# Window attention of a perceiver block: four buffers for the difference vectors, GpSimd three units ahead, and the doubling copies shared between SyncE's and ScalarE's queue

## The edit

`vectors` gets four slots (`apart_points` keeps two), and GpSimd makes the vectors of unit m+3 ahead of normalising unit m. The waits before a slot is written again are thus those of the unit four back. Of the four doubling copies of a unit SyncE begins two in layer 1 and three in layer 2; ScalarE begins the others, at the head of its pass over the unit two back.

```diff
-VSLOTS, HSLOTS, TSLOTS = 2, 2, 2
+VSLOTS, ASLOTS, HSLOTS, TSLOTS = 4, 2, 2, 2
+AHEAD = 3
...
         def apart_at(n, point):
-            return (n % VSLOTS) * APART + point * BLK + 2 * WIN
+            return (n % ASLOTS) * APART + point * BLK + 2 * WIN
...
             if n >= VSLOTS:
                 before = n - VSLOTS
                 engine.wait_ge(scores_ready, before + 1)
+                engine.wait_ge(apart_ready, before + 1)
                 engine.wait_ge(twice_in[before % TSLOTS], 64 * (before // TSLOTS + 1))
...
+        SP_COPIES = 2 if layer == 0 else 3
+
+        def double_one(engine, n, copy):
+
+            heads, part = divmod(copy, 2)
+            engine.dma_start(twice[64 * part:64 * part + 64, n % TSLOTS, heads, :],
+                             vectors[64 * heads:64 * heads + 64, n % VSLOTS, :]).then_inc(twice_in[n % TSLOTS], 16)
...
                 if n >= TSLOTS:
                     sp.wait_ge(mapped_done, MAPS * (n - TSLOTS + 1))
-                for heads in range(2):
-                    rows = slice(64 * heads, 64 * heads + 64)
-                    for part in range(2):
-                        sp.dma_start(twice[64 * part:64 * part + 64, n % TSLOTS, heads, :], vectors[rows, n % VSLOTS, :])\
-                            .then_inc(twice_in[n % TSLOTS], 16)
+                for copy in range(SP_COPIES):
+                    double_one(sp, n, copy)
...
-            for n in range(2):
+            for n in range(AHEAD):
                 make_vectors(pool, gp, n)
...
             for m in range(NUNITS):
-                if m + 2 < NUNITS:
-                    pool.wait_ge(apart_ready, m + 1)
-                    make_vectors(pool, gp, m + 2)
+                if m + AHEAD < NUNITS:
+                    make_vectors(pool, gp, m + AHEAD)
...
+            def double_heads(n):
+                act.wait_ge(vectors_ready, n + 1)
+                if n >= TSLOTS:
+                    act.wait_ge(mapped_done, MAPS * (n - TSLOTS + 1))
+                for copy in range(SP_COPIES, 4):
+                    double_one(act, n, copy)
+
+            double_heads(0)
+            double_heads(1)
...
             for n in range(NUNITS):
+                if n + 2 < NUNITS:
+                    double_heads(n + 2)
                 copy_probsT(n, 0)
                 copy_probsT(n, 1)
...
-"apart_points", [P, VSLOTS * APART]
+"apart_points", [P, ASLOTS * APART]
```

More of the change, by code:

```diff
@@ L1585, in program @@
         setup_constants(nc, g)
-        with nc.sbuf_tensor("vectors", [P, VSLOTS, UNIT * WIN], F16) as vectors,              nc.sbuf_tensor("apart_points", [P, VSLOTS * APART], F16) as apart,              nc.sbuf_tensor("by_head", [P, HSLOTS, HEADS, UNIT * WIN], F16) as by_head,              nc.sbuf_tensor("twice", [P, TSLOTS, 2, UNIT * WIN], F16) as twice,              nc.sbuf_tensor("w_undo", [P, 1], F32) as w_undo,              nc.sbuf_tensor("b_scaled", [P, 1], F32) as b_scaled,              nc.sbuf_tensor("zeros", [P, 512], F16) as zeros:
+        with nc.sbuf_tensor("vectors", [P, VSLOTS, UNIT * WIN], F16) as vectors,              nc.sbuf_tensor("apart_points", [P, ASLOTS * APART], F16) as apart,              nc.sbuf_tensor("by_head", [P, HSLOTS, HEADS, UNIT * WIN], F16) as by_head,              nc.sbuf_tensor("twice", [P, TSLOTS, 2, UNIT * WIN], F16) as twice,              nc.sbuf_tensor("w_undo", [P, 1], F32) as w_undo,              nc.sbuf_tensor("b_scaled", [P, 1], F32) as b_scaled,              nc.sbuf_tensor("zeros", [P, 512], F16) as zeros:
             g["w_undo"], g["b_scaled"] = w_undo, b_scaled
```

## The program it belongs to

```python
center = feats[:, :, None, :]                                   # (B, N, 1, C)
for inds in inds_list:                                          # 4 sorted orders, windows of K = 10
    neigh = gather(feats, inds)
    gf = concatenate([broadcast_to(center, (B, N, k, C)), neigh - center], axis=-1)
...
x16 = x.astype(float16).astype(float32)
qh = x16.reshape(B * N, k, nheads, headdim)
scores = einsum('bihd,bjhd->bhij', qh, qh) / sqrt(headdim)
attn = softmax(scores, axis=-1)
out = einsum('bhij,bjhd->bihd', attn, qh).reshape(B * N, k, total)
fused = out @ W_lin.T + b_lin
```

## Baseline

| | |
|---|---|
| median of three runs | 2397.47 us |
| profiled execution | 2396.77 us |
| its span | 2394.6 us |
| TensorE matmul busy | 1339.6 us (56%) |
| VectorE busy | 1181.2 us (49%) |
| GpSimd busy | 781.6 us (33%) |
| ScalarE busy | 658.8 us (28%) |
| idle of GpSimd before `vectors` (L671), mostly on DMA `twice<-vectors` | 883.8 us |
| idle of TensorE before `ps_mapped` (L850), mostly on DMA `twice<-vectors` | 392.4 us |
| issue to landing, `twice<-vectors` / `by_head<-vectors` | 2.3 us / 2.0 us |

### One profiled run, no edit

The page is one execution under the profiler, slowest core; times in us unless marked ns, Lnnn a source line. Parts: engine busy times, 40 slices in busy tenths (PEclk is TensorE's granted clock), DMA queues, the critical chain, the costliest instruction groups (busy, mean ns, idle before and its releaser), DMA issues. The chain is left out here.

```text
span 2394.6 us, 135738 instructions
## 1 busy us (share of the span) xinstructions
PE 1339.6 (56%) x62417; PEld 1011.8 (42%) x62417; DVE 1181.2 (49%) x2801; ACT 658.8 (28%) x1244; POOL 781.6 (33%) x608
## 2 busy tenths in 40 slices
PE   4000755555555556555374666666666666612599
PEld 3000324444444445445223555555555555502244
DVE  6997744344444444444564454444544544545210
ACT  6100112222222222222122443444444444300100
POOL 2000014444444444444002444444444444325000
PEclk8555876767766776677796888888888888855799
DMA  6001423333333333333342333333333333242100
GB/s 215 20 0 23 101 75 79 88 86 86 83 92 87 86 88 81 95 79 90 84 91 66 85 89 82 94 86 84 92 81 92 89 82 86 59 139 57 36 0 18
DMA packets 130838, 188.27 MB, mean 79 GB/s; under 512 B 26000, under 2 KB 117616, under 8 KB 130736
## 3 DMA queue, kind: packets, MB, share of 16 engines
q1 hardware_dynamic: 127424, 173.55, 30.7%
q0 software_dynamic: 2896, 13.11, 1.7%
q10 hardware_dynamic: 416, 0.46, 0.1%
HBM read 49.72 MB, written 7.41 MB: 24 GB/s over the span
## 5 line engine op out<-in xcount | busy, mean ns | idle before, releaser
L945 DVE COPY apart_points<-vectors 128x960 f16<-128x960 f16 x176 | 210.4, 1196 | 836.9 <-POOL vectors L671 747.1
L671 POOL TENSOR_TENSOR vectors<-sorted_rows,centre 128x960 f16<-128x960 f32 x176 | 333.0, 1892 | 883.8 <-DMA twice<-vectors 856.5
L850 PE MATMUL ps_mapped<-w_near,twice 128*30 128x32 f16 (+1 forms) x22528 | 283.9, 204 | 392.4 <-DMA twice<-vectors 378.2
L768 ACT ACTIVATE mapped<-ps_mapped 128x512 f32<-128x512 f32 x528 | 302.7, 590 | 645.1 <-PE ps_mapped L850 645.0
L850 PEld LDWEIGHTS ps_mapped<-w_near,twice 128*30 128x30 f16 x22528 | 240.5, 105 | 423.2 <-issue 232.4
L740 POOL TENSOR_TENSOR probs<-exps,point_inv 128x480 f32<-128x480 f32 x352 | 377.9, 1095 | 18.5 <-DVE point_inv L995 18.5
L860 PE MATMUL ps_probsT<-ident,probs 128*128 128x128 f32 x1408 | 236.8, 308 | 82.8 <-POOL probs L740 66.9
L883 PE MATMUL outs<-probsT,mapped 128*32 128x30 f32 x16896 | 255.7, 216 | 4.4 <-issue 3.5
L837 PE MATMUL scores<-by_head,apart_points 128*30 128x40 f16 x16896 | 183.4, 195 | 127.0 <-DMA by_head<-vectors 113.8
L883 PEld LDWEIGHTS outs<-probsT,mapped 128*32 128x32 f32 x16896 | 235.2, 130 | 37.4 <-issue 29.9
L837 PEld LDWEIGHTS scores<-by_head,apart_points 128*30 128x30 f16 x16896 | 162.6, 100 | 157.0 <-issue 143.1
(11 more groups left out here) (242 smaller groups left out, 1454.5 us busy)
## 6 DMA issues: line engine op xcount, KB each, us to landing
twice<-vectors SPq DMA_DIRECT2D x704, 120.0 KB, 2.3
by_head<-vectors SPq DMA_DIRECT2D x704, 60.0 KB, 2.0
ordered<-orders_scratch SPq DMA_DIRECT2D x32, 512.0 KB, 8.1
centre<-feats_scratch SPq DMA_DIRECT2D x128, 64.0 KB
mixed<-feats_scratch SPq DMA_DIRECT2D x4, 1024.0 KB, 11.7
raw<-in_L_ffn_down_wq POOLq DMA_DIRECT2D x4, 896.0 KB, 4.8
raw<-in_L_ffn_gate_wq POOLq DMA_DIRECT2D x4, 768.0 KB, 6.8
raw<-in_L_ffn_up_wq POOLq DMA_DIRECT2D x4, 768.0 KB, 5.1
```

What stands on the lines that cost most here:

```text
L671: ins = eng.tensor_tensor(vectors[:, n % VSLOTS].rearrange("p (s c j) -> p s c j", s=STRIPS, j=WIN), rows, mids, ALU.subtract)
L768: sc.activation(mapped[:, n % 2, k * PER_MAP:(k + 1) * PER_MAP, :], ps_mapped[k % 2][:].rearrange("p (b o) -> p b o", o=O), ACT.Copy).then ...
L850: ins = mm(ps_mapped[k % 2][32 * h:32 * h + BLK, i * O:(i + 1) * O], twice[:, slot, h // 2, points], w_near[:, h, :], start=True, stop=Tru ...
L945: vec.tensor_copy(apart[:, at:at + UNIT * BLK].rearrange("p (c j) -> p c j", j=BLK)[:, :, 0:WIN], vectors[:, n % VSLOTS].rearrange("p (c j ...
```

## Expected

A loop of waits was taken to bound the kernel, then TensorE: 88 x (9.09 - 5.7) = 298 plus 88 x (9.09 - 6.8) = 202 us off 2397 gives 1897, put at 1910 us, 8 times in 10 between 1840 and 2030.

## Measured

Change in run time: -26.1%.

The changed kernel takes 1772.02 us (median of four runs, 1770.11 to 1775.44) against 2397.36 us before (median of four as well), a ratio of 0.739 (0.7376 to 0.7404).

What follows compares the result with a forecast made beforehand.

Steps and rivals of the forecast that it cites:

- What bounds the kernel: Both layers: a loop of vectors, SyncE's eight issues and the doubles' landing sets 8.95 us a unit; four slots cut it.
- What is left is TensorE: Both layers after the change: the busiest engine, TensorE, bounds the kernel, at 5.7 and 6.8 us a unit with waits.
- TensorE's work of 5.1 and 6.1 us a unit: TensorE's busy time a unit in layers 1 and 2, read at granted clocks of 0.70 and 0.85.
- a higher clock: TensorE in busier stretches: a higher granted clock would push the time below the likeliest 1910 us; no size given.
- The allowance for hand-overs, 0.6 and 0.7 us a unit: Waits added to TensorE's 5.1 and 6.1 us, making 5.7 us a unit in layer 1 and 6.8 in layer 2.
- The pace before, 9.09 us a unit: Both layers before the change: 11 units in 100 us, 9.09 us each, the start of the forecast gain.
- softmax hand-overs: Hand-overs hidden by the old wait may take back some gain: likeliest time 1910 us instead of 1897.
- ScalarE's issues as the way to the other side: ScalarE's issues block its probability copies, TensorE's weighing waits: 9.3 us a unit, 2435 us; any slowdown over 0.2%: 0.03.
- SyncE's issues: SyncE keeps six or seven issues a unit of about 0.62 us, 3.7 to 4.4 us.

## Afterwards

### Why the direction was right and the size was not

The main cause of the outcome: before, a loop of waits set 8.95 us a unit in both layers. GpSimd could write vectors into one of two slots only when the doubling copies of the unit two back had landed, and those were issued behind the heads' copies of the vectors just made. Four slots cut that loop, and the kernel went from 2397.36 to 1772.02 us. With the slots and the third unit ahead alone, all copies still on SyncE, it took 1847.92 us; with the split of the copies alone, two slots kept, 2306.5 us; and with four slots put to that last kernel and nothing else, 1821.0 us.

- **What bounds the kernel: right.** The prediction took the loop over vectors, eight issues and the landing as the bound. GpSimd's idle time before the vectors fell from 883.8 to 26.3 us, and TensorE's idle time in the two layers by 531 us.
- **What is left is TensorE: right.** In the two layers it is now busy for 389.14 of 426.80 us and 483.79 of 504.30 us.
- **TensorE's work of 5.1 and 6.1 us a unit: this term was mis-sized.** The prediction read it from rows in which the granted clock was 0.70 and 0.85, and kept it. With the idle time gone the clock was 0.97 and 0.98, and the same matmuls took 4.5 and 5.6 us a unit. Over 87 units that is 87 x (5.11 + 6.06) - 873 = 99 us too much. When the kernel before had its TensorE gaps filled with matmuls of zeros, its time stayed at 2400.9 us, yet the clock rose to 0.97 and 0.98 and its own work fell to 4.5 and 5.4 us: the clock follows the filling of the gaps, not the slots as such. The prediction did say that a higher clock would push the time lower, but gave it no number, although it followed from the forecast itself: a TensorE that has become the bound does not idle.
- **The allowance for hand-overs, 0.6 and 0.7 us a unit: too large.** TensorE's idle time left is 37.7 / 87 = 0.4 and 20.5 / 87 = 0.2 us. That is 58 us less than allowed. In layer 1, between 400 and 780 us, its waits for GpSimd's normalised probabilities came to 1.0 us in all.
- **The pace before, 9.09 us a unit: slightly too high,** since it was counted as 11 units in 100 us. Measured over 87 units it was 8.94 and 8.96, which takes 25 us from the forecast gain. The three together are 99 + 58 - 25 = 132 us, against 626 - 87 x (18.18 - 12.5) = 132 us missing from the forecast of the two layers. The prediction took back another 13 us for softmax hand-overs. That makes 145 us against the 138 us by which the forecast was too high; it counted 88 units and these stretches 87, which is 6 us of the difference.
- **ScalarE's issues as the way to the other side: did not come.** The prediction feared 2435 us, if ScalarE's two or one issues a unit blocked it for a copy's landing time. They took 0.47 to 0.90 us each (median 0.49), and no copy's landing time showed in ScalarE.
- **SyncE's issues: counted rightly, but what the split gives had no term.** With all eight issues on SyncE and the rest of the change kept, the kernel took 1847.92 - 1772.02 = 76 us more, 58 of them in layer 1. There SyncE issued back to back for 5.1 us a unit, over TensorE's 4.8, and the centre loads of 5.2 us were no longer absorbed.
- **The third unit ahead** had no term of its own in the prediction. With four slots and two units ahead the kernel took 1821.0 us, 49 us more, and TensorE's waits for the heads' copies around the centre loads were 27.9 us instead of 11.0 between 400 and 780 us.

The Trainium skill, "TensorE: Matmul & The Clock Gate", section "HAM oscillation — how this bites in real kernels", describes a kernel whose short blocks of matmuls are parted by waits for DMA: the engine falls to its lower clock of 1.2 GHz in the wait and begins the next block there, and a loop that keeps it fed stays at 2.4 GHz. This trace agrees in the main: in layer 1's units the granted clock fell 55 times before and 5 times after, and a centre matmul, whose shortest took 262 ns in either kernel, had a median of 382 ns before and of 266 ns after. But not every block behind a wait was slow: of the two units between 800 and 818 us before, the eight centre matmuls took 0.59 us in one and 0.39 us in the other.

### What to carry to other kernels

When a change removes the wait that starves TensorE, its own work has to be re-priced before it is called the next bound: the busy time per unit was read at a granted clock of 0.70 and 0.85, and at 0.97 and 0.98 it was 13% and 7% less. Take the shortest duration of a group beside its mean as a first measure of what the clock holds back. And when a slot's reuse is released by a copy that queues behind the slot's next user, more slots come first: they alone were worth 486 us here. The split of the queue gave 91 us with two slots kept, where its issues are a part of the loop, and 76 us with four slots, most of it in layer 1, where the queue's issues per unit (5.1 us) exceeded the new bound (4.8 us). Stock ahead pays where the queue has a rare long burst, here 49 us.

### What the runs showed of the hardware that was not expected

GpSimd holds some of VectorE's instructions up, and the change moved which. Before, the copy that sets the points apart started just behind GpSimd's normalising and took 1.20 us (median 1204 ns); after, it started just ahead of it (504.89 against 505.05 us below) and took 0.40 us (median 403 ns between 400 and 780 us). The short cast of centres went the other way, from a median of 199 ns to 618 ns in layer 1, and up to 1906 ns. The timeline of the changed kernel:

```profile
501.93 1.90 POOL L673 TENSOR_TENSOR vectors<-sorted_rows,centre 128x960 f16<-128x960 f32 x1
...
502.28 1.61 DVE L1021 CAST centre_in<-centre 128x96 f16<-128x96 f32 x1
...
504.89 0.41 DVE L962 COPY apart_points<-vectors 128x960 f16<-128x960 f16 x1
505.05 2.10 POOL L747 TENSOR_TENSOR probs<-exps,point_inv 128x480 f32<-128x480 f32 x2 [1.22 <-DVE point_inv L1012]
...
507.10 1.90 POOL L673 TENSOR_TENSOR vectors<-sorted_rows,centre 128x960 f16<-128x960 f32 x1
507.13 0.47 DVE L1006 TENSOR_REDUCE row_sum<-exps 128x32 f32<-128x320 f32 x1
...
508.02 1.09 DVE L1012 TENSOR_TENSOR point_inv<-row_inv,of_point 128x96 f32<-128x96 f32 x1
```

The cast ends at 503.89, the vectors at 503.83: it seems to have been let through when GpSimd had finished. The product `point_inv`, which reads two inputs from SBUF, fared alike: begun while the vectors ran, it took 1.09 us and ended at 509.11, behind their 509.00, where it otherwise takes 0.26 us. Between 400 and 780 us it took over 0.6 us in 34 cases of 79, while the reduction `row_sum` kept its 0.47 us under the same vectors. The Trainium skill, "SBUF — State Buffer", section "Who interferes with whom", says of the port pair that the two engines share that "it's an exclusive lock", held for the whole instruction; casts and copies in the two-port modes can take it, and so can a VectorE instruction with two inputs in SBUF against a GpSimd one that reads there. The rows agree for the cast and for `point_inv`. GpSimd's vectors kept their 1.9 us. Little of the kernel's time hung on it: GpSimd normalises with `point_inv`, but TensorE's waits for the normalised probabilities were 1.0 us in those 380 us.
